# Scaled rows by row block, gates next to products in column halves, and new orders in an eight-core graph kernel

**Profiler page.** How to read it: one execution, slowest core, us unless ns; L and a number is a source line. 1 busy time by engine, 2 the same in 40 slices (tenths; PEclk the granted TensorE clock), 3 DMA queues, 4 the chain that set the end, 5 groups by cost and what they waited for, 6 DMA issues and landing times.

```text
span 116.9 us, 2381 instructions; the slowest of 8 cores (115.5 to 116.9 us)
## 1 busy us (share of the span) xinstructions
PE 105.1 (90%) x785; PEld 65.6 (56%) x790; DVE 82.5 (71%) x299; ACT 53.9 (46%) x218; POOL 25.6 (22%) x58
## 2 busy tenths in 40 slices
PE   5949879998699999999999999999999999999910
PEld 4738554474554769546474744333566666679900
DVE  1698999959777499885856872117999101999982
ACT  5452796889666579229579674022500002010110
POOL 2000104150025005206037358102544100000000
PEclk9995999999999999999999999999999999999996
DMA  1899999999999999999981000500000000002100
GB/s 62 170 329 238 299 325 311 352 337 311 332 356 283 287 332 357 334 320 338 335 288 58 0 0 3 179 6 0 0 0 3 6 0 0 0 0 90 50 22 22
DMA packets 8220, 19.68 MB, mean 168 GB/s; under 512 B 1040, under 2 KB 2320, under 8 KB 8208
## 3 DMA queue, kind: packets, MB, share of 16 engines
q1 hardware_dynamic: 8064, 19.47, 52.6%
q10 hardware_dynamic: 144, 0.07, 0.2%
HBM read 19.01 MB, written 0.52 MB: 167 GB/s over the span
## 4 chain that ended last, share of the span: by engine, by line
PE 67%; DMA 13%; SPq 12%; DVE 3%; issue 2%; ACT 0%; DVEq 0%
PE acc L561 22%; PE acc L603 18%; DMA v_sb<-in_v 13%; SPq L954 11%; PE banks L579 9%; PE banks L544 7%; PE banks L603 6%; PE banks L553 2%; PE banks L613 1%; PE banks L590 1%; PE banks L572 1%; DVE k_sb L791 1%; SPq L963 1%; DVE banks L779 0%; SPq L950 0%
## 5 line engine op out<-in xcount | busy, mean ns | idle before, releaser
L561 PE MATMUL acc<-k_sb,z_sb 128*64 128x512 f32 x128 | 30.6, 603 | 0.2
L779 DVE TENSOR_TENSOR banks<-v_sb,banks 128x512 f32<-128x512 f32 (+3 forms) x36 | 20.9, 603 | 9.3 <-PE banks L544 9.1
L674 ACT ACTIVATE k_sb<-banks 128x256 f32<-128x256 f32 (+1 forms) x71 | 23.2, 356 | 8.1 <-PE banks L579 8.0
L653 ACT ACTIVATE k_sb<-banks 128x512 f32<-128x512 f32 (+3 forms) x36 | 17.9, 535 | 9.8 <-PE banks L553 5.5
L791 DVE SCALAR_TENSOR_TENSOR k_sb<-banks,k_sb 128x512 f32<-128x512 f32 (+3 forms) x36 | 20.9, 598 | 0.8 <-ACT k_sb L653 0.3
L603 PE MATMUL acc<-v_sb,u_both 128*64 128x256 f32 (+1 forms) x184 | 21.3, 389 | 0.0
L544 PE MATMUL banks<-ident,v_sb 128*128 128x128 f32 x120 | 18.8, 285 | 1.3 <-DMA v_sb<-in_v 0.7
L603 PEld LDWEIGHTS acc<-v_sb,u_both 128*64 128x64 f32 x184 | 13.0, 137 | 7.6 <-issue 0.9
L544 PEld LDWEIGHTS banks<-ident,v_sb 128*128 128x128 f32 x120 | 14.6, 147 | 4.5 <-issue 2.4
L579 PE MATMUL banks<-ident,k_sb 128*128 128x128 f32 x113 | 16.4, 274 | 0.0
L674 ACT ACTIVATION_READ_ACCUMULATOR k_sb<-banks 128x1 f32 x71 | 15.8, 225 | 0.0
(11 more groups left out here) (64 smaller groups left out, 97.0 us busy)
## 6 DMA issues: line engine op xcount, KB each, us to landing
v_sb<-in_v SPq DMA_DIRECT2D x21, 512.0 KB, 16.5
v_sb<-in_v SPq DMA_DIRECT2D x20, 256.0 KB, 7.6
k_sb<-in_w SPq DMA_DIRECT2D x2, 512.0 KB, 17.6
k_sb<-in_x SPq DMA_DIRECT2D x1, 512.0 KB, 3.9
v_sb<-in_v SPq DMA_DIRECT2D x2, 128.0 KB, 5.7
z_sb<-in_x SPq DMA_DIRECT2D x2, 128.0 KB, 10.8
z_sb<-in_x SPq DMA_DIRECT2D x1, 256.0 KB, 17.2
out_x<-k_sb SPq DMA_DIRECT2D x1, 256.0 KB, 4.4
```

What stands on the lines that cost most here:

```text
L561: mm = pe.matmul(acc[C * h:C * (h + 1), pair, :], z_sb[:, place(m), :], k_row(m, 2 * pair + h), start=(m == 0), stop=True, skip_group_chec ...
L653: act.activation(strip(m, c), bank, ACT.Sigmoid).then_inc(gate_ready, 1)
L674: act.activation(dst, src, ACT.Copy, accum_out=row_parts[:, place(q), turned_slot(g):turned_slot(g) + 1]).then_inc(kt_kept, 1)
L779: v.tensor_tensor(out, rows, other, ALU.add).then_inc(s_ready, 1)
```

**Old kernel.**

| what | value |
|---|---|
| time, median of 3 runs | 118.99 us (118.81 to 119.53) |
| the profiled execution's own time | 118.58 us |
| its span, slowest core (all cores) | 116.9 us (115.5 to 116.9) |
| TensorE matmul busy | 105.1 us, 90% |
| VectorE busy | 82.5 us, 71% |
| ScalarE busy | 53.9 us, 46% |
| GpSimd busy | 25.6 us, 22% |
| chain that ended last | TensorE 67%, loads 13%, queue issue 12%, VectorE 3% |

**Computes.**

```python
Ws = 0.5 * (W + W.T)
A = sigmoid(U @ U.T)
K = Ws * A
deg = max(K.sum(-1), 1e-12);  d = rsqrt(deg)
y = w_scale * (K * d[:, None] * d[None, :]) @ x
x1 = layernorm(x + y)                        # over the 64 columns
E = W + eye(2048)
out = layernorm(x1 + (E @ x1) / E.sum(-1, keepdims=True))
```

**Modification.** It has four parts. The degree, d, the scaled rows and the waits of the products go by row block (16 steps) in place of by group (9 steps), and the first block of a group of two doesn't wait for the group's `own` turning. A gate whose last step ahead, other gates left out, is a product is computed as two matmuls of 64 output rows in the two column halves of the array. The turning of y is written as four steps, one for each half of each pair, which stand side by side in TensorE's and in ScalarE's order. The orders of all four engines up to layer two are new. The loads are the same: `LATE_TILES` is empty, since neither loaded group lies in the last chunk.

```diff
-LAST_STRIP = [max(n for n, (m, c) in enumerate(STRIPS) if group_of(m) == g) for g in range(NGR)]
+LAST_STRIP = [max(n for n, (r, c) in enumerate(STRIPS) if r == m) for m in range(NB)]
...
 PE_ORDER = """
-    move0 stat0 move3 move1 gate0 move2 strip0 strip1 gate1 gate2 gate3 stat1 strip2 gate4 gate5 gate6 gate7
-    strip3 gate8 gate9 gate10 strip4 turn0.2 gate11 stat2 strip5 stat3 gate12 turn0.1 strip6 gate13 prod0.0
-    gate14 strip7 gate15 strip8 gate16 turn0.4 gate17 prod0.1 strip9 turn0.5 gate18 gate19 turn0.7 gate20
-    strip10 strip11 turn1.2 prod1.1 gate21 turn1.8 strip12 gate22 gate23 gate24 strip13 gate25 gate26 turn0.8
-    strip14 strip15 own2 prod1.0 gate27 turn1.5 turn1.6 turn1.7 gate28 turn1.4 turn0.3 strip16 strip17 turn0.6
-    prod3.0 prod2.0 prod3.1 strip18 turn2.4 turn3.4 strip19 turn2.3 turn1.3 gate29 strip20 strip21 prod2.1 own3
-    turn2.8 turn2.7 strip22 turn2.5 strip23 turn2.6 strip24 own4 strip25 prod4.1 prod5.1 strip26 turn3.8 strip27
-    prod5.0 prod4.0 turn3.7 turn3.6 turn3.5 strip28 strip29 gate30 prod6.1 prod7.1 turn4.7 turn4.5 gate31
-    prod6.0 prod7.0 own5 gate32 turn4.6 gate33 strip32 strip33 turn4.8 turn5.6 turn5.7 own6 gate34 gate35 gate36
-    prod8.1 prod9.0 prod9.1 gate37 strip36 turn5.8 turn6.8 strip37 strip38 turn6.7 gate38 own7 prod11.1 prod11.0
-    gate39 turn7.8 strip39 own8 prod10.1 prod13.0 prod12.0 prod10.0 prod15.0 prod14.0 prod8.0 prod13.1 y0
-    prod15.1 prod14.1 prod12.1 layer0.0 layer1.0 y1 layer2.0 layer3.0 layer0.1 layer1.1 layer4.0 layer5.0
+    move0 stat0 move3 strip0 move1 gate0 move2 strip1 gate1 gate2 turn0.1 strip2 gate3 gate4 strip3 gate5 gate6
+    gate7 turn0.2 strip4 gate8 gate9 gate10 stat1 strip5 gate11 gate12 gate13 gate14 strip6 prod0.1 gate15 stat2
+    turn0.7 turn0.5 stat3 strip7 turn0.8 gate16 gate17 strip8 gate18 prod0.0 strip9 gate19 turn0.4 gate20
+    turn0.6 strip10 own2 strip11 gate21 prod1.1 gate22 turn1.2 strip12 turn1.8 gate23 strip13 gate24 turn1.7
+    prod1.0 strip14 turn1.5 gate25 turn1.4 gate26 strip15 turn0.3 gate27 turn1.3 strip16 strip17 prod2.1 prod2.0
+    gate28 prod3.0 turn1.6 strip18 turn2.4 strip19 turn2.3 prod3.1 own3 strip20 turn3.4 turn2.7 gate29 strip21
+    strip22 turn2.6 turn2.5 strip23 turn2.8 prod4.1 prod4.0 strip24 strip25 prod5.0 prod5.1 strip26 turn3.6
+    turn3.8 own4 strip27 turn3.7 turn3.5 strip28 strip29 gate30 prod6.0 prod6.1 prod7.1 turn4.8 turn4.5 own5
+    gate31 prod7.0 turn4.6 turn5.6 gate32 strip32 turn4.7 strip33 turn5.8 prod8.0 gate33 gate34 prod8.1 gate35
+    gate36 prod9.0 gate37 prod9.1 own6 turn5.7 strip36 gate38 strip37 turn6.7 turn6.8 strip38 prod10.0 prod10.1
+    strip39 gate39 own7 own8 turn7.8 prod11.1 prod12.0 prod13.0 prod11.0 prod14.0 prod15.0 prod13.1 y0.0 y0.1
+    prod14.1 prod12.1 prod15.1 layer0.0 layer1.0 y1.0 y1.1 layer2.0 layer3.0 layer0.1 layer1.1 layer4.0 layer5.0
...
-    move0 stat0 move3 move1 move2 strip0 strip1 k0 k1 stat1 strip2 k2 strip3 k3 strip4 degree0 k4 stat2 strip5
-    stat3 k5 strip6 k6 strip7 strip8 k7 k8 degree1 strip9 k9 strip10 strip11 k10 k11 strip12 k12 strip13 k13
-    strip14 strip15 k14 k15 degree2 strip16 strip17 k16 k17 strip18 k18 strip19 k19 strip20 strip21 k20 k21
-    degree3 strip22 k22 strip23 k23 strip24 strip25 k24 k25 strip26 k26 strip27 k27 degree4 strip28 strip29 k28
-    k29 strip30 strip31 k30 k31 degree5 strip32 strip33 k32 k33 strip34 strip35 k34 k35 degree6 strip36 k36
-    strip37 strip38 k37 k38 degree7 strip39 k39 degree8 center0 scale0 center1 center2 scale1 center3 scale2
-    center4 scale3 center5 scale4 center6 scale5 center7 scale6 scale7 norm0 last0 norm1 last1 norm2 last2 norm3
-    last3
+    move0 stat0 strip0 move3 move1 k0 move2 strip1 k1 strip2 k2 strip3 k3 degree0 strip4 k4 stat1 strip5 k5
+    strip6 k6 stat2 stat3 strip7 k7 strip8 degree1 k8 strip9 k9 strip10 strip11 k10 k11 strip12 k12 strip13 k13
+    strip14 k14 degree2 strip15 k15 degree3 strip16 strip17 k16 k17 strip18 k18 strip19 k19 strip20 k20 degree4
+    strip21 strip22 strip23 k21 k22 degree5 k23 strip24 strip25 k24 k25 strip26 k26 degree6 strip27 k27 degree7
+    strip28 strip29 k28 k29 strip30 k30 strip31 degree8 k31 strip32 strip33 k32 degree9 k33 strip34 strip35 k34
+    k35 degree10 degree11 strip36 strip37 k36 degree12 k37 strip38 k38 degree13 strip39 degree14 k39 degree15
+    center0 scale0 center1 scale1 center2 center3 scale2 scale3 center4 center5 scale4 scale5 center6 scale6
+    center7 scale7 norm0 last0 norm1 last1 norm2 last2 norm3 last3
 """
 POOL_ORDER = """
-    diagonal0 diagonal1 z0 diagonal2 z1 diagonal3 z2 diagonal4 diagonal5 z3 diagonal6 diagonal7 z4 diagonal8
-    diagonal9 z5 diagonal10 diagonal11 z6 diagonal12 diagonal13 diagonal14 z7 diagonal15 z8 ones0 first0 first1
-    first2 first3 first4 first5 first6 first7
+    diagonal0 z0 diagonal1 z1 diagonal2 z2 z3 z4 diagonal3 diagonal4 z5 diagonal5 diagonal6 z6 z7 diagonal7 z8
+    diagonal8 z9 z10 diagonal9 z11 diagonal10 z12 ones0 z13 z14 z15 diagonal11 diagonal12 diagonal13 diagonal14
+    first0 diagonal15 first1 first2 first3 first4 first5 first6 first7
 """
...
-def turned_for(g):
-
-    return max([COPIES_BEFORE[TURN_NO[u] + 1] for u in TURNS if u == ("own", (g,)) or u[0] == "turn" and u[1][1] == g], default=0)
+def turned_for(m):
+
+    g = group_of(m)
+    return max([COPIES_BEFORE[TURN_NO[u] + 1] for u in TURNS
+                if u == ("own", (g,)) and m > GROUPS[g][0] or u[0] == "turn" and u[1][1] == g], default=0)
...
+
+def runs_in_halves(s):
+
+    before = [k for k, _ in PE_STEPS[:PE_STEPS.index(("gate", (s,)))] if k != "gate"]
+    return before[-1] == "prod"
+
+
+HALVED_GATES = [s for s in range(NS) if runs_in_halves(s)]
...
+            bank, moving = bank_of("gate", (s,))[:, 0:width], u_move[:, first * P:first * P + width]
+            if s in HALVED_GATES:
+                for h in range(2):
+                    mm = pe.matmul(bank[C * h:C * (h + 1), :], u_stat[:, m * P + C * h:m * P + C * (h + 1)], moving,
+                                   start=True, stop=True, tile_position=(0, C * h))
+            else:
+                mm = pe.matmul(bank, u_stat[:, m * P:(m + 1) * P], moving, start=True, stop=True)
+            mm.then_inc(logit_ready, 1)
 
         def pe_product(pe, m, pair):
-            g = group_of(m)
-            pe_wait(pe, z_ready, g + 1)
-            pe_wait(pe, kt_kept, turned_for(g))
+            pe_wait(pe, z_ready, m + 1)
+            pe_wait(pe, kt_kept, turned_for(m))
             for h in range(2):
                 mm = pe.matmul(acc[C * h:C * (h + 1), pair, :], z_sb[:, place(m), :], k_row(m, 2 * pair + h),
...
-        def pe_y_turned(pe, pair):
+        def pe_y_turned(pe, pair, half):
 
             pe_wait(pe, k_ready, NS)
             pe_wait(pe, kt_kept, COPIES_BEFORE[-1])
-            for half in range(2):
-                pe_wait(pe, y_out, 2 * pair + half + 1)
-                for q in range(2 * half, 2 * half + 2):
-                    t = pe.transpose(yn_bank[half][:, pair, q * P:(q + 1) * P], y_sb[:, pair, q * P:(q + 1) * P], ident[:, :])
-                t.then_inc(yn_ready, 1)
+            pe_wait(pe, y_out, 2 * pair + half + 1)
+            for q in range(2 * half, 2 * half + 2):
+                t = pe.transpose(yn_bank[half][:, pair, q * P:(q + 1) * P], y_sb[:, pair, q * P:(q + 1) * P], ident[:, :])
+            t.then_inc(yn_ready, 1)
...
-        def act_y(act, pair):
...
             act.wait_ge(product_done, max(products_of(range(NB), [pair]), products_of(range(NB // 2), range(PAIRS))))
-            for half in range(2):
-                at = slice(half * CW // 2, (half + 1) * CW // 2)
-                act.activation(y_sb[:, pair, at], acc[:, pair, at], ACT.Copy).then_inc(y_out, 1)
+            at = slice(half * CW // 2, (half + 1) * CW // 2)
+            act.activation(y_sb[:, pair, at], acc[:, pair, at], ACT.Copy).then_inc(y_out, 1)
...
-        def dve_degree(v, g):
-            v.wait_ge(k_ready, LAST_STRIP[g] + 1)
-            v.wait_ge(kt_kept, turned_for(g))
-            v.tensor_reduce(of_group(deg, g), of_group(row_parts, g), AX.X, ALU.add).then_inc(deg_ready, 1)
+        def dve_degree(v, m):
+            v.wait_ge(k_ready, LAST_STRIP[m] + 1)
+            if turned_for(m):
+                v.wait_ge(kt_kept, turned_for(m))
+            v.tensor_reduce(deg[:, place(m):place(m) + 1], row_parts[:, place(m), :], AX.X, ALU.add).then_inc(deg_ready, 1)
...
-        def pool_z(g, n):
-
-            d, rows = of_group(d_sb, n), of_group(z_sb, n)
-            g.wait_ge(deg_ready, n + 1)
-            g.tensor_scalar(d, of_group(deg, n), EPS_DEG, None, ALU.max).then_inc(z_step, 1)
-            g.wait_ge(z_step, n * Z_STEPS + 1)
-            g.tensor_tensor(d, d, of_group(minus_half, n), ALU.pow).then_inc(z_step, 1)
-            for k, (first, end) in enumerate(X_PARTS):
-                if any(first <= place(m) < end for m in blocks_of(n)):
-                    g.wait_ge(x_in[k], 16)
```

(62 more changed lines are left out.)

**Outcome.** About level: a run takes 0.48% less time than it did.

The kernel after takes 118.37 us (median of 12 runs, 118.04 to 118.78). The kernel before took 118.95 us beside it (118.57 to 120.42, 12 runs). The ratio is 0.9952, with a 95% interval from 0.9929 to 0.9975: 0.6 us faster, by half a per cent.

The account below looks back on a forecast made before the run. The prediction took TensorE to bound the kernel, busy for 74.80 of 75 us from 36 to 111 us. It took 0.7 us of earlier idle off 118.99 us to give 118.3 us, with a range from 117.0 to 119.5 us.

Parts of the forecast that it names:

- TensorE bounds the kernel: From 36 us to 111 us TensorE is busy for 74.80 of 75 us; only its work or earlier idle can be won.
- The term of 0.7 us: TensorE from 8 to 36 us: 0.7 us taken from 3.85 us of idle, its own work filling early waits.
- waits for VectorE's products: TensorE's idle from 8 to 36 us: 1.4 us of it put down to these waits, 0.7 us to a load.
- seven more chains on GpSimd: Power and scaling by block: up to 7.4 us more on GpSimd, none of it on the path.
- the start (strips ahead of split copies): Start of TensorE's order: strips ahead of split copies let its own work fill more of the early waits.
- three turnings ahead of strip 14: TensorE's order before strip 14: about three more turnings, some 0.2 us each, to fill early waits.
- the runs of products stay fourteen: TensorE's order: fourteen runs of products as before, each costing about 0.2 us to start, so work hardly shrinks.
- halved gates only move the cost of starting one: Gates on TensorE: the start of about 0.2 us per run stays, and halving gates only moves it.
- scaling the first block earlier: First block of a group, scaled without waiting for the group's own turning: worth nothing while TensorE has other work.
- The strongest way to the other side: Products of blocks 12 to 15 wait for two GpSimd chains, 1.06 us more, and the early gain fails: 120.1 us.

**Why the prediction was right, and where its reasons were not.**

The predicted time was 118.3 us, and the kernel takes 118.37 us (ratio 0.9952). The prediction was right in the bound and in the size; two of its reasons were wrong, and a third, where the idle time is filled, was half right.

The main cause. The gain comes from the new orders from strip 10 on, which need the rows scaled by block and the halved gates. With the old start kept and all else new, the average span of the eight cores fell by 0.5 us (116.51 to 116.01), where the whole change makes 0.5 to 0.6 us (116.40 to 116.51 before, 115.90 after); the time of the slowest core fell to 0.9971 (0.9944 to 0.9999), where the whole change has 0.9952. The new start alone gave 118.80 us, ratio 0.9989 (0.9963 to 1.0016), and an average span of 116.43 us for 116.46. So most of the gain is shown to be made from strip 10 on; what the start adds for the slowest core is open.

How it is made is shown in part. Up to y's first turning TensorE's work without its idle time is 71.1 us before and after, on the cores with the full clock, and behind 36 us it has hardly any idle time in either (0.4 to 0.5 us of 75 on average of the cores). So what is won is idle time ahead of that. In the kernel before, all eight cores stood 0.47 to 0.68 us for VectorE's product at a gate ahead of strip 14, and six of them 0.23 to 0.77 us more for its load. The new order puts more work ahead of strip 14 (a product that needs no bank, two more turnings and an `own` one), spreads turnings and gates between strips 14 and 15, and lets VectorE finish strip 14 first. What is left on every core is a wait of 0.29 us behind strip 15. All waits between 26 and 37 us fell from 0.95 to 0.67 us on average of the cores, and to 0.50 us with the old start. That is 0.3 to 0.45 us of the 0.5 to 0.6 us; where the rest lies, one profiled execution each doesn't show. The same stretch in the new order with only two blocks scaled one by one, and the old orders and whole gates around it, gave 0.2 us (116.44 to 116.25).

Right: that TensorE bounds the kernel and that only its idle time ahead of 36 us can be won. The term of 0.7 us for it was of the right size against the time (0.6 us), but it was chosen, not worked out, and the rows bear it out only loosely: TensorE's waits from 8 to 36 us fell from 3.85 to 3.41 us on average of all cores of one profiled execution each, and from 3.89 to 3.73 us on the cores whose clock was 1.00 there. That the number came so close is in part luck. The waits were also read too small: waits for VectorE's products were 2.0 us and not 1.4, with 0.6 us of them at strips, and 0.7 us more went to its split copies.

Right: seven more chains on GpSimd cost nothing on the path in the new order. GpSimd is busy for 4.6 us more (25.6 to 30.2), below the 7.4 us that were given as the most.

Half right: where the idle is filled. The prediction named the start (strips ahead of split copies) and three turnings ahead of strip 14. The turnings were counted rightly, `own` among them, but the larger piece, a product of about 1 us, was not named, and the start gave nothing by itself. Filling alone is not enough either: with this product and one turning moved ahead of strip 14 and one gate behind it, and nothing else, the kernel took 0.9997 of the time, because TensorE then stood 0.92 us at the turning that needed strip 14's bank. The idle time was a matter of the six banks and VectorE's order as much as of TensorE's.

Wrong: that the runs of products stay fourteen, and so halved gates only move the cost of starting one. The count was right and the conclusion was not. The new order puts gates between products at four places. As whole matmuls these would make four more runs. With every gate whole the kernel took 119.20 us, 0.8 us more than the change and no faster than before (1.0019, 0.9982 to 1.0055); in the timelines each such place cost 0.22 us. The Trainium skill, TensorEngine Tiling (Array Packing), section Key Properties, says that changing the tiling mode, not just the tile, drains TensorE; the traces agree that a change costs time, 0.22 us for the way out and back.

Wrong: that scaling the first block earlier is worth nothing while TensorE has other work. It is what the new order stands on. With the rows scaled by group again the kernel took 129.33 us (1.0879), with four stalls of 1.5 to 2.7 us on the slowest core at products that waited for scaled rows. And with only the middle of the new order over rows scaled by group, TensorE stood 0.5 to 1.1 us at the next product on every core, and nothing was won (0.9996).

The strongest way to the other side, two chains one after the other ahead of the last blocks' products, was well chosen but tied to the wrong orders and mostly to the wrong blocks. Two chains take 2.59 us on GpSimd. With all of the new code but the old orders this did come onto TensorE's path, in four stalls of 1.6 us in all, 0.94 us of it at block 3 at 36.8 us and 0.67 us in three stalls behind 69 us; the kernel took 120.82 us (the prediction's figure for that case was 120.1). The new orders keep block by block enough products ahead of each chain: behind 36 us no product waits.

**What to carry to other kernels.**

On an engine that is already full, a finer grain of a side chain and a cheaper change of mode may each cost or give nothing by themselves and still decide whether a better order can exist: the code alone was 1.4% slower, the whole 0.5% faster. A stretch that starts at one step gets shorter when work is moved ahead of that step, so count idle time and work on both sides of it (here 0.98 us less work behind, 1.09 us more ahead). Before work is moved into a wait, ask what it covered where it stood; here a product without a bank had hidden the wait for a bank. Count the runs of a mode in the new order without the help too, since that is what the help saves.

**What the runs showed of the hardware.**

A chain of three small operations on GpSimd hardly shrinks with its data. The power took 0.57 us for 128x1 and 0.71 us for 128x2, and the scaling 0.29 us for 64 columns and 0.40 for 128; so with the new code in the old orders two blocks one after the other took 2.59 us, and together, from 60.37 to 61.92 us in the kernel before, 1.55 us. The prediction had 1.06 us more for the second chain, and it was 1.04 us.
